# Sparse two-layer GNN kernel: one load queue, late GpSimd sums, full-height first product, reordered stores and verdict

## The edit

- All loads but the 4 KB of diagonal rows are issued by SyncE in one order: adjacency of graphs 0 and 1, of 2 and 3, first weights, second weights, features, second half. Before, ScalarE's queue carried the two weights. Adjacency, features and outputs get DRAM layouts in which one transfer is one contiguous piece.
- VectorE masks the first half in two pieces, and before `bias_columns`, which used to precede it.
- The first TensorE product (`spread(0)`) contracts over 128 rows, 120 of them zero, where it had 8. One filler product and one warm-up product go.
- GpSimd's four sums over 128 x 512 (`adj_eye`, `biased_features`) wait until VectorE has split the second list; the first `adj_eye` used to start as soon as the adjacency was there.
- The verdict's sums of `UE` come from an accumulating output of ScalarE's exponential, where GpSimd added eight 128 x 128 tiles. `count_bad` comes before the third tail's output product (`tail_out(3)`), and covers 52 columns.
- The stores go in the order 0, 3, 1 on SyncE and 2 on ScalarE; SyncE reads the verdict before its last store.
- TensorE, ScalarE and VectorE get new orders throughout, and the PSUM buffers new homes.

```diff
-WARM = 6
+WARM = 5
-        sel = sb("sel", [OWN, SLOTS, HALVES, NG])
+        sel = sb("sel", [P, SLOTS, HALVES, NG])
-        DROW = sb("diag_rows_sb", [OWN, P])
+        DROW = sb("diag_rows_sb", [P, P])
...
-            eng.dma_start(A[0][:, :, :], adjT[:, 0:W]).then_inc(s_A[0], 16)
+            for pair in (0, 1):
+                eng.dma_start(A[0][:, 2 * pair:2 * pair + 2, :], adjT[pair * P:(pair + 1) * P, :]).then_inc(s_A[pair], 16)
+            eng.dma_start(CF[:, :], first).then_inc(s_first, 16)
+            eng.dma_start(CW[:, 0:2 * P], w2a).then_inc(s_w2, 16)
+            eng.dma_start(XT[0][:, :, :], xT[0:P, :]).then_inc(s_XT[0], 16)
...
-            for t in range(TAILS):
-                if t == TAILS - 1:
-                    eng.wait_ge(s_verdict, 1)
-                    flagged = eng.value_load(verdict[0:1, 0:1])
-                eng.wait_ge(dve_tail[t], at(TAIL_DVE, 0, "norm2"))
-                eng.dma_start(out[:, bass.ds(TAIL_GRAPHS[t][0] * P, len(TAIL_GRAPHS[t]) * P)], of(OUT, t)).then_inc(s_out, 16)
+            for t in STORES[:-2]:
+                store(eng, t)
+
+            eng.wait_ge(s_verdict, 1)
+            flagged = eng.value_load(verdict[0:1, 0:1])
+            store(eng, STORES[-2])
...
             spread(0)
-            idles("deg0", 1)
             degrees(0)
...
-                eng.activation(of(UE, t), bank(stay)[:, 0:len(TAIL_GRAPHS[t]) * P], ACT.Exp).then_inc(empties(stay), 1)
+                eng.activation(of(UE, t), bank(stay)[:, 0:len(TAIL_GRAPHS[t]) * P], ACT.Exp, accum_out=steepest_[:, t:t + 1])\
+                   .then_inc(empties(stay), 1)
...
-            eng.dma_start(DROW[:, :], diagonal).then_inc(s_diag, 16)
-            eng.dma_start(CF[:, :], first).then_inc(s_first, 16)
-            eng.dma_start(CW[:, 0:2 * P], weights[:, 0:2 * P]).then_inc(s_w2, 16)
+            eng.wait_ge(s_drow, 1)
+            eng.dma_start(DROW[0:OWN, :], diagonal).then_inc(s_diag, 16)
...
-            bias_columns()
             mask(0)
             rank(0, "top")
             rank(0, "left")
             split_direct(0, "hi")
             rank(0, "more")
             split_direct(0, "rest")
-            counts(0, "found")
+            bias_columns()
             split_direct(0, "mid")
             rank(1, "top")
+            value(0, "differ")
+            counts(0, "found")
             split_direct(0, "lo")
+            value(0, "dval")
             counts(0, "count")
...
             biased(3)
-            norm2(1)
+            support(2)
             sum2(3)
-            support(2)
-            keep_verdict()
             biased(2)
             stats_of(3, 1)
             sum2(2)
             moments_of(3, 1)
+            moments_of(1, 1)
             stats_of(2, 1)
+            keep_verdict()
             moments_of(2, 1)
             norm2(3)
+            norm2(1)
             norm2(2)
...
             def adj_eye(h):
-                eng.wait_ge(s_A[h], 16)
+                adjacency(eng, h)
+                eng.wait_ge(dve_splitL[1], at(SPLIT, 0, "lo"))
                 eng.tensor_tensor(AI[:, h * GRAPHS:(h + 1) * GRAPHS, :], A[h][:, :, :],
                                   ident.unsqueeze(1).broadcast_to([P, GRAPHS, P]), ALU.add).then_inc(s_AI, 1)
...
-                eng.tensor_scalar(flagged_[:, :], flags.rearrange("p a b -> p (a b)"), -1.0 if force_dense else 0.0, None, ALU.is_gt)
-                eng.wait_ge(s_steep, OWN)
-                eng.tensor_scalar(unfit[:, :], steepest_[:, :], STEEP, None, ALU.is_gt).then_inc(s_judged, 1)
+                eng.tensor_scalar(unfit[:, 0:FLAGS * GRAPHS], flags.rearrange("p a b -> p (a b)"), -1.0 if force_dense else 0.0, None, ALU.is_gt)
+                for t in range(TAILS):
+                    eng.wait_ge(*taken(f"t1_{t}"))
+                eng.tensor_scalar(unfit[:, FLAGS * GRAPHS:UNFIT], steepest_[:, :], STEEP, None, ALU.is_gt).then_inc(s_judged, 1)
```

More of the change, by code:

```diff
@@ L101, in wait, with gnn_kernel @@
         eng.wait_ge(sem, value)
-def gnn_kernel(nc, adjT, diagonal, xT, first, b2, weights, wd2T, bg, out, force_dense=False):
+def gnn_kernel(nc, adjT, diagonal, xT, first, b2, w2a, weights, wd2T, bg, out, force_dense=False):
     f32, bf16, i32 = mybir.dt.float32, mybir.dt.bfloat16, mybir.dt.int32
@@ L195, in gnn_kernel @@
         s_dsq, s_hotD, s_mask, s_AI, s_xtb, s_least = sem("diag_squared"), sem("diag_hot_done"), sem("off_diagonal_made"), sem("adj_eye_done"), sem("xT_biased"), sem("least_done")
-        s_deg, s_steep, s_judged, s_worst, s_verdict, s_onesw = (sem(n) for n in (
-            "degree_pool", "steepest_done", "judged", "worst_done", "verdict", "ones_made"))
+        s_deg, s_judged, s_worst, s_verdict, s_onesw = (sem(n) for n in (
+            "degree_pool", "judged", "worst_done", "verdict", "ones_made"))
         filled, emptied = [sem(f"filled{b}") for b in range(8)], [sem(f"emptied{b}") for b in range(8)]
@@ L291, in take, with stored, store, adjacency @@
             eng.sem_clear(signal)
+        def stored(t):
+            mine = out[TAIL_GRAPHS[t][0] * P:(TAIL_GRAPHS[t][-1] + 1) * P, :]
+            return mine.rearrange("(p n) c -> p (n c)", n=len(TAIL_GRAPHS[t]))
+        def store(eng, t):
+            eng.wait_ge(dve_tail[t], at(TAIL_DVE, 0, "norm2"))
+            eng.dma_start(stored(t), of(OUT, t)).then_inc(s_out, 16)
+        def adjacency(eng, h):
+            if h == 0:
+                eng.wait_ge(s_A[0], 16)
+                eng.wait_ge(s_A[1], 16)
+            else:
+                eng.wait_ge(s_A[2], 16)
@@ L312, in _ @@
                 eng.sem_inc(dn_begin, 1)
[L313 to L316, removed]
+                for t in range(TAILS):
+                    eng.wait_ge(dn_dve["stored"], TAIL_GRAPHS[t][0] // GRAPHS + 1)
+                    eng.dma_start(stored(t), of(OUT, t)).then_inc(d_store, 16)
+                eng.wait_ge(d_store, 16 * TAILS)
         @block.tensor
@@ L508, in _ @@
             spread(0)
-            idles("deg0", 1)
             degrees(0)
             lin1(0)
-            project(0)
             degrees(1)
             project(1)
+            project(0)
+            starts(0)
             turn("direct", 0)
-            starts(0)
+            bd_product()
             lin2(0, 0)
+            lin2(0, 1)
             spread(1)
-            lin2(0, 1)
-            bd_product()
+            turn("direct", 1)
+            starts(1)
             centred()
-            starts(1)
+            messages(0, 0, 0)
@@ L523, in _ @@
+            look_up(0, 1, 0)
+            spread(2)
+            look_up(0, 0, 1)
             look_up(0, 0, 0)
-            turn("direct", 1)
-            look_up(0, 1, 0)
-            lin1(1)
[L527 to L534, removed]
+            list_features(0, 0)
+            list_features(0, 1)
+            look_up(1, 1, 0)
@@ L535, in _ @@
+            look_up(1, 0, 0)
+            look_up(0, 1, 1)
+            lin1(1)
             list_features(1, 1)
+            look_up(1, 0, 1)
+            lin1(2)
+            list_features(1, 0)
             lin2(1, 1)
+            turn("list", 0)
+            messages(0, 1, 1)
             look_up(1, 1, 1)
-            look_up(1, 0, 1)
+            spread(3)
             lin2(1, 0)
-            lin1(2)
-            turn("list", 0)
-            messages(1, 0, 0)
-            messages(1, 1, 0)
@@ L544, in _ @@
[L544 to L550, removed]
+            lin2(2, 1)
+            messages(1, 1, 0)
+            lin1(3)
+            lin2(2, 0)
+            messages(2, 1, 1)
+            messages(1, 0, 0)
+            lin2(3, 0)
             messages(2, 0, 0)
+            lin2(3, 1)
+            messages(3, 0, 0)
             turn("list", 1)
-            messages(0, 0, 0)
+            messages(3, 1, 0)
@@ L554, in _ @@
             spread(4)
             spread(5)
[L556 to L561, removed]
+            folded()
             tail_lin1(0)
             residual(0, 0)
+            lin1(4)
+            residual(0, 1)
+            tail_lin2(0, 0)
+            lin1(5)
+            tail_lin2(0, 1)
+            lin2(4, 0)
             messages(0, 1, 3)
-            residual(0, 1)
             lin2(4, 1)
-            tail_lin2(0, 0)
@@ L568, in _ @@
-            lin2(4, 0)
+            messages(4, 0, 2)
+            messages(4, 0, 3)
+            messages(4, 0, 1)
+            messages(0, 1, 2)
             messages(4, 1, 1)
-            tail_lin2(0, 1)
-            messages(4, 0, 1)
             lin2(5, 1)
             tail_lin1(1)
+            tail_out(0)
             residual(1, 0)
@@ L748, in _ @@
+            make_choose()
+            squares(0)
             exp_bias()
-            squares(0)
-            negatives(0)
             gauss(0)
+            negatives(1)
             copy_degrees(0)
-            make_choose()
+            lay_b2(0, 1)
             exp1(0, 1)
             exp1(0, 0)
+            lay_b2(0, 0)
+            copy_features(1)
+            log1(0, 0)
+            log1(0, 1)
```

(116 more changed lines are left out.)

138 lines of the change are left out of this document (60 added, 78 removed), and 16 rows, old and new, of the table STAYS.

## The computation

```python
def gnn0(r, e, A):                                   # ssp(x) = softplus(x) - ln 2
    g = jnp.exp(coeff * (e[..., None] - offsets)**2)            # 64 offsets
    h = ssp(jnp.einsum('bijg,fg->bijf', g, W1) + b1)
    Wf = (jnp.einsum('bijf,gf->bijg', h, W2) + b2) * A[..., None]
    rf = jnp.einsum('bjd,fd->bjf', r, Wa)
    y = jnp.einsum('bjf,bijf->bif', rf, Wf * A[..., None])
    y = ssp(jnp.einsum('bif,df->bid', y, Wd1) + bd1)
    return jnp.einsum('bid,ed->bie', y, Wd2) + bd2

def gnn1(x, adj):
    adj = adj + jnp.eye(N)
    d = adj.sum(axis=2) ** -0.5
    return jnp.einsum('bnm,bme->bne', d[:, :, None] * adj * d[:, None, :], x @ weight) + bias

x = layernorm(x + gnn0(x, adj, adj))
x = layernorm(x + gnn1(x, adj))
```

## Baseline

| | before |
|---|---|
| time, median of 3 runs (lowest to highest) | 78.21 us (77.21 to 78.25) |
| the profiled execution's own time | 76.82 us |
| its span, slowest core (all cores) | 75.0 us (73.4 to 75.0) |
| TensorE busy | 64.2 us (86%) |
| VectorE busy | 50.0 us (67%) |
| ScalarE busy | 49.9 us (67%) |
| GpSimd busy | 20.2 us (27%) |
| GpSimd's first sum over the adjacency (128 x 512, line 1307) begins | 5.63 us into the span |

### One profiled run, no edit

The page is one execution under the profiler, slowest core; times in us unless marked ns, Lnnn a source line. Parts: engine busy times, 40 slices in busy tenths (PEclk is TensorE's granted clock), DMA queues, the critical chain, the costliest instruction groups (busy, mean ns, idle before and its releaser), DMA issues.

```text
span 75.0 us, 1457 instructions; the slowest of 8 cores (73.4 to 75.0 us)
## 1 busy us (share of the span) xinstructions
PE 64.2 (86%) x427; PEld 51.0 (68%) x427; DVE 50.0 (67%) x226; ACT 49.9 (67%) x113; POOL 20.2 (27%) x53
## 2 busy tenths in 40 slices
PE   3999998599999999899999999999999999826000
PEld 1298577588499993899588955699999997413000
DVE  2107999999999999999700430004489999997700
ACT  0608669689999999988399859987735045560400
POOL 6899682920005910000000000072004000290000
PEclk9999999999999999999999999999999999995555
DMA  0699700000000000000000000000000000032030
GB/s 1 140 272 235 249 0 0 4 0 0 0 9 0 0 4 0 0 0 0 9 0 0 0 0 0 0 0 0 0 0 13 0 0 0 0 144 70 9 76 3
DMA packets 2042, 2.32 MB, mean 31 GB/s; under 512 B 232, under 2 KB 1392, under 8 KB 2032
## 3 DMA queue, kind: packets, MB, share of 16 engines
q1 hardware_dynamic: 1728, 1.97, 8.7%
q10 hardware_dynamic: 304, 0.24, 1.5%
HBM read 1.68 MB, written 0.52 MB: 29 GB/s over the span
## 4 chain that ended last, share of the span: by engine, by line
PE 53%; DVE 21%; ACT 6%; DMA 6%; issue 4%; POOL 2%; ACTq 1%; POOLq 0%
PE bank L455 15%; PE bank L438 12%; DMA first_weights<-first 6%; DVE hot L988 4%; PE bank L429 4%; PE bank L485 4%; PE bank L476 4%; DVE left L911 3%; PE bank L467 3%; DVE ranks L918 3%; DVE Z L1005 2%; PE bank L495 2%; PE bank L368 2%; ACT dist L687 2%; ACT listed L692 1%
## 5 line engine op out<-in xcount | busy, mean ns | idle before, releaser
L1333 POOL TENSOR_TENSOR steepest<-steepest,UE 128x128 f32<-128x128 f32 x8 | 3.7, 457 | 35.8 <-ACT UE L722 35.0
L438 PE MATMUL bank<-later_weights,H 128*128 128x128 f32 x96 | 12.7, 277 | 0.0
L438 PEld LDWEIGHTS bank<-later_weights,H 128*128 128x128 f32 x96 | 11.8, 192 | 0.4
L1005 DVE TENSOR_TENSOR Z<-bank,RF 128x512 f32<-128x512 f32 (+1 forms) x10 | 5.8, 578 | 8.4 <-PE bank L438 8.4
L455 PEld LDWEIGHTS bank<-hot,Z 128*128 128x128 f32 x80 | 9.6, 192 | 2.1 <-issue 2.0
L455 PE MATMUL bank<-hot,Z 128*128 128x128 f32 x80 | 10.3, 278 | 0.4 <-DVE Z L1005 0.4
L657 ACT ACTIVATE EX<-bank,first_weights 128x512 f32<-128x512 f32 x12 | 7.9, 697 | 3.1 <-PE bank L429 3.1
L665 ACT ACTIVATE H<-EX,halfc 128x512 f32<-128x512 f32 x12 | 8.8, 731 | 1.0 <-PE bank L438 0.9
L672 ACT ACTIVATE bank<-b_rows 128x512 f32<-128x512 f32 x12 | 7.3, 615 | 0.3 <-DVE Z L1005 0.3
L429 PE MATMUL bank<-G,first_weights 64*128 64x512 f32 x24 | 7.4, 698 | 0.0
L988 DVE TENSOR_SCALAR hot<-rows,ranks,squareD 128x128 f32<-128x128 f32 x24 | 7.1, 362 | 0.0
(11 more groups left out here) (149 smaller groups left out, 129.2 us busy)
## 6 DMA issues: line engine op xcount, KB each, us to landing
A<-adjT SPq DMA_DIRECT2D x2, 256.0 KB, 4.9
XT<-x_features SPq DMA_DIRECT2D x2, 256.0 KB, 5.6
out_nodes<-OUT SPq DMA_DIRECT2D x1, 256.0 KB, 2.4
later_weights<-weights SPq DMA_DIRECT2D x1, 192.0 KB, 5.9
later_weights<-weights ACTq DMA_DIRECT2D x1, 128.0 KB, 5.6
out_nodes<-OUT SPq DMA_DIRECT2D x1, 128.0 KB, 1.8
out_nodes<-OUT SPq DMA_DIRECT2D x2, 64.0 KB, 2.5
first_weights<-first ACTq DMA_DIRECT2D x1, 102.0 KB, 4.6
```

Source lines behind the costliest of these rows:

```text
L438: last = eng.matmul(bank(stay)[:, bass.ts(p, P)], H[i][:, bass.ts(p, P)], W2T, start=False, stop=p == SLOTS - 1, skip_group_check=True)
L1005: last = eng.tensor_tensor(into, from_, rf, ALU.mult)
```

## Measured

The edit saved 5.5% of the run time.

| | before | after |
|---|---|---|
| time, median of 4 executions (lowest to highest) | 77.91 us (77.21 to 78.25) | 73.42 us (72.94 to 73.82) |
| ratio, 95% interval | | 0.9447 (0.9332 to 0.9563) |
| profiled execution's own time / span of its slowest core | 76.82 / 75.0 us | 73.82 / 72.1 us |
| median span of the 8 cores | 74.5 us | 70.75 us |
| TensorE / VectorE / ScalarE / GpSimd busy | 64.2 / 50.0 / 49.9 / 20.2 us | 62.2 / 48.2 / 49.9 / 16.1 us |

The kernel became 4.5 us faster. The two profiled executions are only 3.0 us apart (76.82 and 73.82); the medians of their cores' spans are 3.75 us apart.

A forecast was written before the change was run, and what follows sets the result against it. The prediction took VectorE's chain to bound the kernel until about 30 us, then TensorE until the tails. Gains of 1.9 us before TensorE's dense part, 0.8 and 0.6 made 3.3 us, 74.9 us; allowing for waits it forecast 75.1 us, 73.1 to 77.3.

The forecast's parts named there:

- Until about 30 us the kernel is bound by the chain through VectorE: Kernel before, first 30 us: VectorE's chain sets the pace; after that TensorE is full, 12.00 of 12.00 us, until the tails.
- Whatever starts TensorE's dense part earlier moves the end with it: Start to end of the kernel: an earlier dense part of TensorE should move the end; 1.9 us counted before that part.
- VectorE starts earlier, 1.0 us: Start: mask near 5 us, ahead of the bias columns; only VectorE's idle wait for first weights counted, 1.0 us gained.
- GpSimd's sums late, 1.2 us: First half: four VectorE subtractions took 2.36 us beside GpSimd's sums, 1.13 without; putting the sums late gives 1.2 us.
- Two value steps cost 0.3 us: Before TensorE's dense part: two value steps now precede the split, costing about 0.3 us, estimated from 0.15 us each.
- An earlier verdict gives 0.8 us: End: TensorE waits for the verdict's inputs until 67.79 us before the last output product; an earlier verdict gives 0.8 us.
- The last store in its own queue gives 0.6 us: End: the last two stores are issued from one queue in 1.23 us; a separate queue for the last gives 0.6 us.
- weights that come late: Start: loads issued one behind another bring weights late; part of the slower case, 79.7 us, chance of slower 0.06.

## Afterwards

### Why the prediction was right, and where its terms were not

The forecast was 75.1 us (73.1 to 77.3) from a sum of 3.3 us; measured were 73.42 us, 4.5 below before. Direction and range held, near the range's lower end, and the sum had wrong terms in it. Below, the turned product is the first product of TensorE that needs the ranks, and the last tile the last normalised one of the output.

The main cause of the outcome is the front half of the change: the loads and their new DRAM layouts, the mask's order, GpSimd's long sums put late, and the full-height first product. With the front half alone the kernel before ran at 0.9471 of its time, the whole change at 0.9447. (The four executions with the front half alone took 73.20 to 74.87 us, so the rest of the change can still be worth up to 1 us.) Two things carry it: the loads in one queue in order of need, and GpSimd's long sums put late. In the kernel after, weights issued from a second queue again cost 2.1 us (76.04 us), and early sums 2.0 us (75.39 us). The two overlap: both undone together, with the old mask order and an 8-row first product, cost 3.3 us (76.76 us). Late sums alone in the kernel before gained 1.0 us (76.78 against 77.75); the one queue alone was not tried there.

A smaller part comes from the new orders of the tails, which the forecast had only as a verdict and a store: from TensorE's first wait in the tails to the last tile it was 6.2 to 6.4 us before, 5.9 to 6.0 with late sums alone, and is 4.7 after.

- "Until about 30 us the kernel is bound by the chain through VectorE": only up to the turned product. Behind it, at 13.94 us, TensorE of the slowest core before had one wait of more than 0.15 us until 64 us, 0.39 us at 30.
- "Whatever starts TensorE's dense part earlier moves the end with it": right. TensorE was busy 12.00 of 12.00 us in the middle in both kernels. Four kernels with the new orders took 54.87 to 54.92 us from the turned product to the last tile of the latest core, whatever the former's start between 13.16 and 16.17 us. But before, this stretch was 57.1 us, so it became 2.2 us shorter as well: late sums alone bring it to 56.1, and the new orders do the rest. The forecast booked the late sums only ahead of the turned product.
- "VectorE starts earlier, 1.0 us": failed. The mask came even earlier than forecast, 3.38 us and not 5. With the bias columns put ahead of it again it started at 6.34, and the kernel took 73.69 us against 73.42, no measurable loss. It moved the median core's turned product by 0.9 us, and the latest core's not.
- "GpSimd's sums late, 1.2 us": right in kind and too small. Undoing it cost 2.0 us. The subtractions were only the part seen in one row: with early sums a 128 x 1 operation of VectorE took 1.25 us beside a sum, against 0.15, and a second pair of sums made TensorE wait 0.70 us for one of VectorE's tiles (`pick`) at 22 us.
- "Two value steps cost 0.3 us": not measured by themselves. They are in the order after, and the last split started at a median of 10.53 us with them, against 13.62 before.
- "An earlier verdict gives 0.8 us": failed. With the old verdict, GpSimd's eight additions and the old places, the kernel took 73.49 us. The last tile came 0.5 us later, and the stretch behind it was shorter by as much. A counting product that ran at 67.79 us beside a waiting TensorE looked like the last wait; it was worth 0.5 us at the last tile and nothing at the end.
- "The last store in its own queue gives 0.6 us": failed. From the last tile to the end the median core took 3.44 us before and 3.30 after. The store leaves at once, but from ScalarE's queue it landed 2.6 to 3.7 us after its issue, where one of the same size in SyncE's queue took 1.6.
- The loads stood in the prediction only as a risk, weights that come late. It was the other way round: this is the term that was missing. With two queues the first weights took 3.8 to 5.5 us to land, and where they came last TensorE stood idle for 2.65 us and then ran at a granted clock of 0.50. The prediction read one core of one execution, and a load that is late on one core of eight can't be seen there.

Three terms, 2.4 us of the 3.3 booked, came to nothing in the time. The sums gave 0.8 us more than booked, and the loads 2.1 us that were not booked. That the forecast still came within 1.7 us of the time is luck: a missing term stood in for three empty ones.

What stays open: the new orders, banks, layouts, the mask in two pieces, stores and lighter verdict gave 1.0 us (0.9865) when the rest of the front half was undone. On top of the front half their gain lies between nothing and 1 us. The tails show where it can come from, but no order was tried by itself, and neither were the layouts. Whether the full-height first product gives time stays undecided too (0.9637, interval 0.9327 to 0.9948, with 8 rows).

### What to carry to other kernels

When all cores must finish, read the start of every core, and ask what the latest one waited for: a change that helps the median core is worth nothing if the latest waits for something else. In this kernel it paid to put the loads that start the chain ahead of all others in one queue, and to keep GpSimd's long operations out of the stretches in which VectorE is the limit; for their price, look at all of VectorE's operations beside them and not at one row. A wait that stands last in a tail is not proven to set the end; undo it alone before booking it.

### What the runs showed of the hardware

- A VectorE operation on 128 x 1 elements took 1.25 us beside a GpSimd sum of 1.26 us, and 0.15 us without it.
- A wait of 2.65 us at the start of a span brought TensorE's granted clock to 0.50 (1.2 GHz) in the window from 9 to 12 us and 0.66 until 17; over the span that core's mean was 0.925. Another core with 2.64 us of wait had 0.50 in the same window but 1.00 from 12 us on, a mean of 0.958, and started its turned product at 14.53 us; cores with waits of 0.9 to 1.5 us had 0.959 to 0.979.
- The degree product right behind a first product of 8 rows took 2.08 us, and behind one of 128 rows (120 of them zero) 1.06 us, on the same core number; over the cores it was 2.08 against 1.06 to 1.92. In both the granted clock is shown as 1.00: at the start of a span, the time of a product tells more than that column.
- One transfer of 102 KB took 3.8 to 5.5 us to land over the cores of one execution when it was issued from a second queue, and 3.3 to 4.0 us in the one queue, behind 256 KB of adjacency.
- A store of 64 KB issued from ScalarE took 2.6 to 3.7 us to land over the cores of the kernel after, and one of the same size issued from SyncE 1.6 us.
